# Values by head pairs through staging tiles, first heads loaded between the query stores

## The edit

Values no longer stay in the arena. Each projected value tile goes through one of five staging tiles and is stored, all 16 heads as float32, by pairs of heads. For each tile ScalarE writes the magnitudes and VectorE takes the running maximum, in place of the grouped reductions. After the last store heads 0 and 1 are loaded back, rounded beside the last queries (two heads, not four), and written straight into the tile that attention reads; heads 2 to 15 are rounded by GpSimd in attention, one of 12 steps in each of rows 3 to 14 (before: two steps in each of rows 7 to 12), set between the row's maximum and the unpacking. Turned queries have four buffers, not two. The keys of heads 0 and 1 and the first half of their queries are loaded by SyncE in `prepare`, between the stores of the last queries; the second half of head 0's queries is issued at its end, that of head 1's at the start of attention. The key buffer, `q_rep`, `v_head` and their semaphores are made ahead of both stages.

```diff
@@ -26,8 +26,8 @@
 BIAS_ROWS = 96
 MX_FLOOR = 2.0 ** -119
 
-EARLY_HEADS = 4
 GROUP = 2
+EARLY_HEADS = GROUP
...
@@ -109,9 +109,6 @@
     B = PIECE // MX
     HALF_Q = QT // 2
 
-    GROUPS = {8: [(0, 5)], 9: [(13, 18)], 16: [(5, 9)], 17: [(18, 22)], 24: [(9, 13)], 25: [(22, 26)], 29: [(26, 30)],
-              33: [(30, 34)], 37: [(34, 38)], 41: [(38, 42)], 45: [(42, 46)], 48: [(46, 49)], KT - 1: [(49, KT)]}
-
 
     FIRST_QUERY, SECOND_X = 22, 38
     STATISTICS, PER_TILE = [10, 40], [1, 2]
...
 
     def place(t):
 
         return t // 2 + t % 2 * WORDS if t < BYTE_TILES else t
 
-    def late_places(first, words, dt=F32):
-
-        v = arena[:, first:first + words]
+
+    at = [K]
+
+    def view(words, dt=F32):
+        v = arena[:, at[0]:at[0] + words]
+        at[0] += words
         return v if dt == F32 else v.bitcast(dt)
 
-    BIAS_FIRST, BIAS_TILE, BIAS_STEP = BYTE_TILES * C, BYTE_TILES, 4
-    W_TILE = 39
-    W_FIRST = W_TILE * C
-    bias = late_places(BIAS_FIRST, F + C)[0:BIAS_ROWS]
-    mid, lo, b_parts = (late_places(BIAS_FIRST + (F + C) + i * (F + C) // 2, (F + C) // 2, BF16)[0:BIAS_ROWS]
-                        for i in range(3))
-    assert BIAS_FIRST + (F + C) * 5 // 2 <= W_FIRST
-    w = [late_places(W_FIRST + i * PIECE, PIECE) for i in range(2)]
-    wq8 = late_places(W_FIRST + 2 * PIECE, PIECE // 4, I8)
-    wi = late_places(W_FIRST + 2 * PIECE + PIECE // 4, PIECE // 2, BF16)
-    assert W_FIRST + 2 * PIECE + PIECE * 3 // 4 <= KT * C
+    BIAS_STEP = 4
+
+    V_TILES, Q_TILES = 5, 4
+    bias = view(F + C)[0:BIAS_ROWS]
+    mid, b_parts = (view((F + C) // 2, BF16)[0:BIAS_ROWS] for i in range(2))
+    w = [view(PIECE) for i in range(2)]
+    wq8, wi = view(PIECE // 4, I8), view(PIECE // 2, BF16)
+    v_tile = view(V_TILES * C).rearrange("p (u c) -> p u c", c=C)
+    stage = view(2 * 3 * CC * P).bitcast(BF16).rearrange("p (u n k) -> p u n k", u=2, k=2 * P)
+    vabs = view(2 * C).rearrange("p (u c) -> p u c", c=C)
+    v8 = view(GROUP * KT * HD // 4, I8).rearrange("p (h t d) -> p h t d", h=GROUP, d=HD)
+    assert at[0] <= KT * C
+
+    assert KT * GROUP * HD <= (F + C) * 2 + PIECE
+    v_first = arena[:, K:K + KT * GROUP * HD].rearrange("p (t c) -> p t c", c=GROUP * HD)
 
     with Phase(nc, "p") as ph:
         wkv = ph.sb("wkv", [P, CC, 2 * C])
...
@@ -281,11 +278,22 @@
                 w_ = 2 * P if g < PAIRS else REST
                 sp.dma_start(k_cols[:, :, 2 * g * P:2 * g * P + w_], stage[:, g % 2, :, 0:w_]).then_inc(k_stored[g % 2], 16)
 
-            def store_late_values(t):
+            def store_values(t):
                 sp.wait_ge(v_taken, t + 1)
-                sp.dma_start(late_v_dram[:, :, place(t), :].rearrange("g p c -> p g c"),
-                             v32[:, place(t), EARLY_HEADS * HD:C].rearrange(
-                                 "p (g c) -> p g c", c=GROUP * HD)).then_inc(late_v_stored, 16)
+                sp.dma_start(v_dram[:, :, place(t), :].rearrange("g p c -> p g c"),
+                             v_tile[:, t % V_TILES, :].rearrange("p (g c) -> p g c", c=GROUP * HD)).then_inc(
+                                 v_stored[t % V_TILES], 16)
+
+            def load_keys(h):
...
+                for s in range(3):
+                    sp.dma_start(k_parts[s * HD:(s + 1) * HD, h, :],
+                                 k_dram[s, h * HD:(h + 1) * HD, :]).then_inc(head_loaded[h], 16)
+
+            def load_queries(h, half, sem):
+                tokens = slice(half * HALF_Q * P, (half + 1) * HALF_Q * P)
+                for s in range(3):
+                    sp.dma_start(q_rep[s * HD:(s + 1) * HD, h, tokens],
+                                 q_dram[h * HD:(h + 1) * HD, tokens]).then_inc(sem, 16)
 
             k_cols = k_dram.rearrange("s (j p) n -> p (s j) n", p=P)
             def load_x(half):
...
@@ -331,21 +339,31 @@
             store_keys(PAIRS - 1)
             store_keys(PAIRS)
             for t in range(2 * PAIRS - 2, KT):
-                store_late_values(t)
+                store_values(t)
+            for i in range(V_TILES):
+                sp.wait_ge(v_stored[i], 16 * ((KT + V_TILES - 1 - i) // V_TILES))
+            sp.wait_ge(b_stored, 16)
+            sp.wait_ge(w_bytes, PIECES)
+            sp.dma_start(v_first.rearrange("p t c -> p (t c)"),
+                         v_dram[0].rearrange("p t c -> p (t c)")).then_inc(v_first_loaded, 16)
+
             for t in range(HALF_Q, QT):
-                if t > HALF_Q:
-                    store_query(t - 1)
-                for h in heads_beside(t):
-                    sp.wait_ge(v16_ready, h + 1)
-                    sp.dma_start(v_dram[h], v16[:, h % 2].rearrange("p t d -> p (t d)")).then_inc(v_stored[h % 2], 16)
-            store_query(QT - 1)
-            for i in range(2):
-                sp.wait_ge(q_stored[i], 16 * (QT // 2))
-                sp.wait_ge(v_stored[i], 16 * (EARLY_HEADS // 2))
-            sp.wait_ge(late_v_stored, 16 * KT)
+                store_query(t)
+                if t == HALF_Q + 1:
+                    sp.wait_ge(k_stored[0], 16 * ((PAIRS + 2) // 2))
+                    sp.wait_ge(k_stored[1], 16 * ((PAIRS + 1) // 2))
+                if HALF_Q + 1 <= t <= HALF_Q + 2:
+                    load_keys(t - HALF_Q - 1)
+                if t == HALF_Q + 3:
+
+                    for i in range(Q_TILES):
+                        sp.wait_ge(q_stored[i], 16 * (HALF_Q // Q_TILES + 1))
+                if HALF_Q + 3 <= t <= HALF_Q + 4:
+                    load_queries(t - HALF_Q - 3, 0, head_loaded[t - HALF_Q - 3])
+            for i in range(Q_TILES):
+                sp.wait_ge(q_stored[i], 16 * (QT // Q_TILES))
+            load_queries(0, 1, late_q_loaded[0])
             sp.wait_ge(w_stored, 16 * PIECES)
-            sp.wait_ge(k_stored[0], 16 * ((PAIRS + 2) // 2))
-            sp.wait_ge(k_stored[1], 16 * ((PAIRS + 1) // 2))
 
...
@@ -466,6 +484,9 @@
                 if t:
                     act.wait_ge(kT_ready, item_of["k", t - 1] + 1)
                 nc.scalar.activation(parts[0:r, 0, :], kq[0:r, :], ACT.Copy).then_inc(hi_ready, 1)
+                act.wait_ge(v_taken, t + 1)
+                after_first(act, vmax_done, t - 1)
+                nc.scalar.activation(vabs[0:r, t % 2, :], v_tile[0:r, t % V_TILES, :], ACT.Abs).then_inc(vabs_ready, 1)
                 act.wait_ge(rest_ready, t + 1)
                 nc.scalar.activation(parts[0:r, 1, :], rest1[0:r, :], ACT.Copy).then_inc(mid_ready, 1)
 
...
@@ -518,8 +539,7 @@
 
             def widen_values(h):
                 act.wait_ge(v8_ready, h + 1)
-                after_first(act, v_stored[h % 2], 16 * (h // 2))
-                nc.scalar.activation(v16[:, h % 2], v8[:, h % 2], ACT.Copy).then_inc(v16_ready, 1)
+                nc.scalar.activation(v_head[:, h], v8[:, h], ACT.Copy).then_inc(v_head_ready, 1)
 
...
@@ -581,25 +602,21 @@
 
             def take_values(t):
                 r = rows(t)
-                if t == BIAS_TILE:
-                    dve.wait_ge(b_stored, 16)
-                if t == W_TILE:
-                    dve.wait_ge(w_turned, 2 * PIECES)
+                if t >= V_TILES:
+                    dve.wait_ge(v_stored[t % V_TILES], 16 * (t // V_TILES))
+                    dve.wait_ge(vabs_ready, t - V_TILES + 1)
                 if t == FULL:
-                    steps.then_wait(nc.vector.memset(v32[:, FULL, :], 0.0))
+                    steps.then_wait(nc.vector.memset(v_tile[:, t % V_TILES, :], 0.0))
                 dve.wait_ge(v_ready, t + 1)
-                nc.vector.tensor_tensor(v32[0:r, place(t), :], ps_v[0:r, t % 2, :], bkv[0:r, C:2 * C],
+                nc.vector.tensor_tensor(v_tile[0:r, t % V_TILES, :], ps_v[0:r, t % 2, :], bkv[0:r, C:2 * C],
                                         ALU.add).then_inc(v_taken, 1)
 
-            def largest_values(t):
-
-                for first, last in GROUPS.get(t, ()):
-                    some = v32[:, first:last, :].rearrange("p t c -> p c t")
-                    dve.wait_ge(v_taken, t + 1)
-                    steps.then_wait(nc.vector.tensor_reduce(largest[:], some, AX.X, ALU.max, apply_absolute_value=True))
-                    steps.then_wait(nc.vector.tensor_tensor(v_scale[:], v_scale[:], largest[:], ALU.max))
-                    if t == FULL:
-                        dve.sem_inc(vmax_done, 1)
+            def largest_value(t):
+                r = rows(t)
+                dve.wait_ge(vabs_ready, t + 1)
+                after_first(dve, vmax_done, t)
+                nc.vector.tensor_tensor(v_scale[0:r, :], v_scale[0:r, :], vabs[0:r, t % 2, :],
+                                        ALU.max).then_inc(vmax_done, 1)
 
 
...
@@ -674,8 +691,9 @@
                 dve.wait_ge(q8_ready, t + 1)
 
             def value_bytes(h):
-                after_first(dve, v16_ready, h - 1)
-                nc.vector.tensor_tensor(v8[:, h % 2], of_head(h), inverse_of(h, KT), ALU.mult).then_inc(v8_ready, 1)
+                if h == 0:
```

(117 more changed lines are left out.)

41 lines of the change are left out of this document (14 added, 27 removed).

## What the kernel has to compute

```python
h = layernorm(x)                                          # x: 2048 tokens x 512
q = (h @ Wq + bq) / sqrt(32); k, v = split(ctx @ Wkv + bkv)   # ctx: 6404 x 512; 16 heads of 32
q = fq_sym(q, axis=-1); k = fq_sym(k, axis=-1)            # int8 levels, one scale for each row and head
v = fq_sym(v, axis=2)                                     # one scale for each channel, its maximum over all keys
attn = fq_unsigned(softmax(q @ k.T), axis=-1)             # 255 levels, one scale for each row
x = x + (attn @ v) @ Wp + bp
x = x + ffn(layernorm(x))                                 # MXINT8 blocks of 32, 512 -> 2048 -> 512, tanh gelu

def fq_sym(x, axis):
    s = max(max(abs(x), axis) / 127, 1e-8)
    return clip(round(x / s), -127, 127) * s
```

## The kernel as it stood

| | |
|---|---|
| median of 3 runs | 2727.17 us (2725.52 to 2740.77) |
| profiled execution | 2737.58 us, span 2735.8 us |
| first score of `attention`, last chunk that VectorE takes there | 563.3 us, 2427.5 us |
| busy over the span | VectorE 91%, TensorE 82%, ScalarE 72%, GpSimd 52% |
| busy from 100 to 200 us | TensorE 87.3 us, VectorE 92.3 us, ScalarE 43.8 us |
| busy from 200 to 300 us | TensorE 90.0 us, VectorE 73.5 us, ScalarE 40.3 us |
| busy from 300 to 400 us | TensorE 92.6 us, VectorE 65.9 us, ScalarE 38.6 us |

### Its profile

How to read it: one execution, slowest core, us unless ns; L and a number is a source line. 1 busy time by engine, 2 the same in 40 slices (tenths; PEclk the granted TensorE clock), 3 DMA queues, 4 the chain that set the end, 5 groups by cost and what they waited for, 6 DMA issues and landing times. The chain is left out here.

```text
span 2735.8 us, 52956 instructions
## 1 busy us (share of the span) xinstructions
PE 2249.1 (82%) x20003; PEld 1193.3 (44%) x20020; DVE 2492.6 (91%) x3592; ACT 1983.4 (72%) x1813; POOL 1419.5 (52%) x1855
## 2 busy tenths in 40 slices
PE   8899899968888888788888788888887777867886
PEld 4444454424444444444444444444444444433443
DVE  6998667879999999999999999999999999957997
ACT  3344333458888888888888888888988888864665
POOL 2432222136556575666757667675775758552001
PEclk9999999967677777777777876787777888779999
DMA  7565445489999999999999999999999999991000
GB/s 228 123 146 114 89 97 120 90 190 175 197 177 202 203 181 197 181 197 185 191 210 180 193 200 193 192 183 211 178 197 194 189 195 175 180 213 43 16 16 27
DMA packets 1389368, 442.13 MB, mean 162 GB/s; under 512 B 1323924, under 2 KB 1364372, under 8 KB 1387576
## 3 DMA queue, kind: packets, MB, share of 16 engines
q1 hardware_dynamic: 1378472, 397.08, 76.7%
q10 hardware_dynamic: 10736, 43.11, 6.3%
HBM read 78.99 MB, written 42.35 MB: 44 GB/s over the span
## 5 line engine op out<-in xcount | busy, mean ns | idle before, releaser
L888 DVE TENSOR_SCALAR_CACHE_REDUCE arena<-a_ps_s 128x1281 f32<-128x1281 f32 (+1 forms) x1280 | 1826.3, 1488 | 46.1 <-PE a_ps_s L833 38.1
L940 ACT ACTIVATE arena<-arena,a_bias,a_row_scale 128x3328 uint8<-128x3328 f32 (+1 forms) x512 | 1560.4, 3048 | 257.4 <-POOL a_bias L1003 255.7
L833 PE MATMUL a_ps_s<-arena,a_q_rep 96*128 96x512 bf16 (+2 forms) x3840 | 1232.4, 443 | 325.0 <-DVE arena L888 290.7
L846 PEld LDWEIGHTS a_ps_o<-a_v_head,a_nT 128*128 128x128 f16 x13056 | 529.6, 103 | 295.2 <-issue 160.9
L833 PEld LDWEIGHTS a_ps_s<-arena,a_q_rep 96*128 (+1 forms) x3840 | 314.6, 109 | 767.8 <-DVE arena L888 417.8
L1010 POOL CAST a_nT<-arena 128x1664 int16<-128x1664 uint8 x256 | 401.8, 1570 | 352.3 <-DMA arena<-arena 349.5
L846 PE MATMUL a_ps_o<-a_v_head,a_nT 128*128 128x32 f16 x13056 | 518.8, 183 | 43.4 <-POOL a_nT L1011 39.8
L1011 POOL CAST a_nT<-arena 128x1664 int16<-128x1664 uint8 x256 | 402.9, 1574 | 0.0
L358 POOL TENSOR_TENSOR p_rest<-p_kq,p_parts 128x512 f32<-128x512 f32 (+1 forms) x51 | 88.8, 1742 | 317.2 <-ACT p_parts L468 317.2
L999 POOL TENSOR_SCALAR a_row_max<-a_row_max,a_part_max 128x1 f32<-128x1 f32 x256 | 92.2, 360 | 246.6 <-DVE arena L888 229.3
L388 PE MATMUL p_ps_k<-p_wkv,p_ctxT 128*128 128x512 f32 (+1 forms) x408 | 190.3, 611 | 0.0
(11 more groups left out here) (151 smaller groups left out, 1943.0 us busy)
## 6 DMA issues: line engine op xcount, KB each, us to landing
k_parts_transposed<-p_stage SPq DMA_DIRECT2D x25, 768.0 KB, 7.0
p_ctx<-in_ctx_dram SPq DMA_DIRECT2D x25, 512.0 KB, 5.8
arena<-k_parts_transposed ACTq DMA_DIRECT2D x48, 240.1 KB, 4.0
late_values<-arena SPq DMA_DIRECT2D x51, 192.0 KB, 6.9
a_late_v<-late_values ACTq DMA_DIRECT2D x6, 1632.0 KB, 9.6
arena<-in_L_ffn_W_dram SPq DMA_DIRECT2D x8, 1024.0 KB, 8.1
arena<-k_parts_transposed ACTq DMA_DIRECT2D x48, 160.1 KB, 3.8
a_q_rep<-q_transposed ACTq DMA_DIRECT2D x48, 128.0 KB, 5.4
```

Source lines behind the costliest of these rows:

```text
L833: last = nc.tensor.matmul(ps_s[:, b, n0:n0 + w], q, k_parts[0:3 * HD, slot, start[c] + n0:start[c] + n0 + w], start=True, stop=True)
L846: last = nc.tensor.matmul(ps_o[:, u, 0:HD], nT[:, u, j, :], v_head[:, v_slot, j, :], start=(j == 0), stop=(j == KT - 1))
L888: nc.vector.tensor_scalar(s_row[:, u, start[c]:start[c] + size[c]], ps_s[:, (u + c) % 2, 0:size[c]], 1.0, None, ALU.mult, ALU.max, accum_o ...
L940: nc.scalar.activation(out, s_row[:, u, keys_of_half[half]], ACT.Exp, scale=row_scale[:, u, 0:1], bias=bias[:, u:u + 1], accum_out=zsum[:, ...
```

## A guess before measuring

Context tiles were taken as bound mostly by TensorE, with VectorE as full from 100 to 200 us, and attention as paced by VectorE. Terms -7 + 6 - 9 - 4 = -14 us gave 2713 us, range 2688 to 2738.

## Timing with the edit

Run time went down by 1.2%.

The changed kernel takes 2696.91 us (median of 4 runs, 2693.2 to 2701.92) against 2729.48 us before: a ratio of 0.9875, 95% interval 0.984 to 0.991, 33 us faster. The profiled executions are 39 us apart (spans 2735.8 and 2696.7 us).

| stretch of the profiled execution | before | after | difference | forecast |
|---|---|---|---|---|
| start to the last value tile taken (context tiles) | 505.2 | 477.8 | -27.4 | -7 |
| from there to the last operation of the first stage on VectorE (last eight query tiles) | 45.9 | 47.7 | +1.8 | +6 |
| from there to the first score | 12.2 | 3.5 | -8.7 | -9 |
| first to last score (attention) | 1863.7 | 1859.7 | -4.0 | -4 |
| last score to the end | 308.8 | 308.0 | -0.8 | 0 |

The account below looks back on a forecast made before the run.

Parts of the forecast that it names:

- the start of attention: Between the first stage's end and the first score: the wait from 553.6 to 563.3 us nearly goes, 9 us saved.
- the last query tiles: End of the first stage: a 9 us stall for the reload, 3 given back, so the stage ends about 6 us later.
- The term of the context tiles: Up to 505 us: VectorE loses some 19 us and bursts holding up the keys; 7 us of TensorE's idle time back.
- TensorE giving back all of its idle time: Context tiles, the faster case: if the bursts cost TensorE all of its idle time, the kernel is near 2690 us.
- The load of the first two heads: End of the first stage: takes about 9.6 us, lands near 533 us; VectorE wants it at 524.5, stalling 9 us.
- Attention itself: In attention, paced by VectorE: rounding in 12 single steps removes some scattered waits for TensorE; 4 us saved.
- the slower case that was feared: Attention: 1.15 us steps ahead of unpacking make values late in 12 rows per head; with the full reload stall, 2750 us.

## Afterwards

### Why the forecast held, and where it was too small

The kernel was forecast at 2713 us, within 2688 to 2738, with "within 1%" the likeliest outcome; it took 2697 us, 1.25% faster, the outcome that had been given a chance of 0.27. It held by the width of its range. The direction was right, the start of attention was right to half a microsecond, and the last query tiles were 4 us off. The term of the context tiles was forecast at -7 us and is -27.4 us; nearly all of the miss is there.

**The main cause.** The kernel before found the values' largest magnitudes by reductions, most of 3.8 us and two of 4.7, standing on 13 of 51 tiles. With the running maximum alone put into the kernel before, it took 2703 us against 2727 and the last context tile came at 479.0 instead of 505.2 us; with reductions of the same sizes put back into the changed kernel it took 2719 us against 2697 and the last tile came at 503.9 instead of 477.8 us. So 26 of the 27 us of the context tiles, and 22 to 24 of the 33 us in the medians, come from replacing the reductions.

**What of them costs.** It is not VectorE's total. With 17.6 us of VectorE work put back evenly in 0.69 us pieces, the last tile moved by only 2.9 us. With the same instructions, and only the maximum behind the weight operations on 16 tiles (operations on the feed-forward block's weights, 2.28 us each), it moved by 7.1 us. The rest, about 16 to 17 us, is put down to long pieces piled on single tiles. That is a difference, and holds if the parts add up, which no run shows. What speaks for it: reductions cut into pairs, on the tiles with less weight work, came 15.6 us sooner than the long ones at 55 us of VectorE both, and 6.9 us sooner than the same pairs one tile earlier. A part of the 15.6 us is order again, as the pairs also let GpSimd in ahead of half of the weight operations.

**The step of the forecast that failed.** It reasoned from sums: reductions and maxima 54 us against 35, VectorE loses 19, "TensorE idles only some 30 us between 100 and 400 us, so I expect 7 us of it back". It did name the bursts as the point, but priced them as a small share of that idle time. So the term for the context tiles was sized wrong, -7 where -27.4 was measured. Two things were missed. First, about half of TensorE's idle time came with those reductions: with a 4.7 us reduction, its maximum and a 2.3 us weight reduction ahead of them the next keys were taken 7.7 us late, and TensorE then stood for 7.3 us (about 3.8 of these are GpSimd's waits for VectorE, see below). Over the context tiles its idle time went from 33.5 to 15.6 us; with the running maximum alone it was 16.3, with the reductions put back 32.5. Second, busy time was taken as full work: the same matmuls were busy 442.0 us before and 432.4 after. Around its idle stretches TensorE was granted the lower of its two clocks for a part of the time (in the 7.5 us after that gap the granted clock was 0.62, and eight projection matmuls took 5.37 us, not 3.60). So 18 us are idle time and 9.5 us are matmuls that run at full clock again; the idle time was no upper bound. The forecast's own remark, that TensorE giving back all of its idle time would end near 2690, was nearer than its centre.

**The contention it did not see.** The 0.69 us maximum was counted as a cost alone. Its place ahead of the weight operation is worth 7 us by two traces (2.4 us by the medians, which can't tell it apart). GpSimd splits the keys by two subtractions, with a ScalarE step between them. In the kernel before, the weight operation (two operands) starts just ahead of the first, which then takes up to 3.2 us instead of 1.2. In the changed kernel the first takes 1.2 to 1.7 us on 15 of the 16 tiles, the weight operation 3.2 us instead of 2.3, and the second subtraction, which waits for it, 2.4 us instead of 1.2. The pair as a whole gains nothing over the kernel before (156 us over all tiles, 152 there); ScalarE's work between and behind them comes sooner. With the maxima behind the weight operations TensorE waited 14.9 us for ScalarE and 2.5 for the second subtraction, with them ahead 5.0 and 10.5, and its matmuls were busy 437.7 and 432.4 us. With the reductions left in place the same order brought nothing: 16 added maxima turned TensorE's 25.6 us of waiting for ScalarE and 7.9 for the second subtraction into 7.2 and 27.0, and the last tile came at 505.5 us. This is as the Trainium skill has it (SBUF — State Buffer, "SBUF: two separate sides"): the port pair that VectorE and GpSimd share is an exclusive lock, held by whichever starts first for its whole instruction. The trace agrees in both orders. A reduction with one operand doesn't take part: GpSimd's subtraction took 1.16 us beside a 4.66 us reduction.

**The load of the first two heads** was forecast to stall VectorE for 9 us and lengthen the last query tiles by 6; the stall was 2.64 us and the stretch 1.8 us longer. VectorE was busy 3.7 us less there, the two heads fewer, but waited 5.5 us more: 2.6 for the load, and most of the rest for projected queries. The load took 6.7 us from issue, where 9.6 had been taken from the loads of attention, which run beside its transposes, and it was issued 6.4 us after the first of the last stores, where about 9 had been reckoned.

**The start of attention**: forecast 9 us saved, measured 8.7. With the reductions put back, 8.4 us of the gain were left in the medians, and its first score came 8.2 us sooner after the last context tile than before the change.

**Attention itself**: forecast 4 us saved by finer rounding steps, measured 4.0 in the two traces. This isn't shown, and the agreement is luck as far as the runs tell: six kernels with the attention code of before, the kernel before among them, had 1845 to 1865 us for the same stretch, so 4 us is within what executions differ by. Up to the first score the two traces are 34.3 us apart, which is all that the medians differ by. Nor does anything show the slower case that was feared, values late behind the single rounding steps: VectorE's idle time there did not grow.

One thing stays open: a kernel with 16 additional 0.69 us maxima took 8 us more than the kernel before in the median. Its one trace, of its fastest execution, has the first score within 0.7 us of it and can't say where.

### What to carry to other kernels

Where one engine serves a chain tile by tile, price a long operation by what stands behind it on its tile, not by its share of the engine's sum: cut it to a piece for each tile, and put pieces on the tiles where the engine has least. On stretches where TensorE is nearly full, look at the granted clock and at matmul durations after each gap before taking its idle time as the most that can be won. And look at records that are longer than their neighbours of the same shape: on VectorE and GpSimd it was here a wait for the other, and moving one independent operation between them decides who pays. Look then at what waits for each of the two: it helped where ScalarE's work behind the first subtraction was late, and not where the keys themselves were.

### What the runs showed of the hardware

- A VectorE operation with two operands and a GpSimd one exclude each other, and the wait is inside the busy record of the later one: GpSimd's difference 1.16 us alone and up to 3.2 us behind a 2.28 us weight operation; the weight operation 2.28 us alone and 3.25 us behind the difference. A one-operand reduction of 4.66 us left GpSimd's difference at 1.16 us. Engine sums hide this: VectorE's maxima and weight operations sum to 86.3 and 86.4 us in two orders that are 7.1 us apart.
- After 7.33 us without work TensorE's next eight 128x512 matmuls took 5.37 us instead of 3.60 (granted clock 0.62 from 118.7 to 126.2 us); after 4.46 us of idle time they took 4.16 us, after 2.45 us 4.60 us.
- A 1.6 MB load in contiguous rows of 13 KB landed in 6.7 us beside stores in the first stage, against a median of 8.0 us for the same shape in attention.
